# Fill of a cross-attention and feed-forward kernel: how the turned queries reach the score operand

## The edit

In the fill, for sequences 0 to 7, the turned queries no longer pass through the scratch buffers. Each 32-row block of `xT_hi` goes straight to its place in `qT`, four transfers of 64 KB for each of the two high copies, issued by SP behind the spreading of the keys. The low part goes in four transfers that ACT issues, ahead of its `reciprocal` and `exp` of the step. SP no longer waits for a write to DRAM there. From sequence 8 on nothing moves differently; only the counts that the waits compare with are shifted.

```diff
--- before.py
+++ after.py
@@ -161,6 +161,13 @@
         def quad(q):
             return 0 <= q < NQ
 
+
+        def hi_transfers(s):
+            return 2 * J * min(s // R + 1, 2) + 2 * max(s // R - 1, 0)
+
+        def lo_transfers(s):
+            return J * min(s // R + 1, 2) + max(s // R - 1, 0)
+
         def x_of(s):
             return x_t[s // R % XS][:, s % R, :]
 
@@ -189,15 +196,23 @@
                 sp.dma_start(lo_scratch[s % R], xT_lo[s % 2][:].bitcast(F32)).then_inc(qlo_out[s % 2], 16)
 
             def queries_hi_back(s):
-                sp.wait_ge(qhi_out[s % R], 16 * (s // R + 1))
+                sp.wait_ge(qhi_out[s % R], 16 * (s // R - 1))
                 for r in (0, 2):
                     sp.dma_start(qT[s % R][r * HD:(r + 1) * HD].rearrange("d j g t -> d j (g t)").bitcast(F32),
                                  hi_scratch[s % R].rearrange("(j d) c -> d j c", j=J)).then_inc(qhi_in[s % R], 16)
 
             def queries_lo_back(s):
-                sp.wait_ge(qlo_out[s % 2], 16 * (s // 2 + 1))
+                sp.wait_ge(qlo_out[s % 2], 16 * (s // 2 + 1 - R))
                 sp.dma_start(qT[s % R][HD:2 * HD].rearrange("d j g t -> d j (g t)").bitcast(F32),
                              lo_scratch[s % R].rearrange("(j d) c -> d j c", j=J)).then_inc(qlo_in[s % R], 16)
+
+            def queries_hi_direct(s, r):
+                sp.wait_ge(qhi_done, s + 1)
+                if s >= R:
+                    sp.wait_ge(sc_done, G * (s - R) + G)
+                for j in range(J):
+                    sp.dma_start(qT[s % R][r * HD:(r + 1) * HD, j].rearrange("d g t -> d (g t)").bitcast(F32),
+                                 xT_hi[s % R][j * HD:(j + 1) * HD, :].bitcast(F32)).then_inc(qhi_in[s % R], 16)
 
             def load_keys(s):
                 if s >= 2:
@@ -237,11 +252,9 @@
                 if j < R:
                     load_x(R + j)
                 if filled(j):
-                    queries_hi(j)
-                    queries_lo(j)
                     keys_spread(j)
-                    queries_hi_back(j)
-                    queries_lo_back(j)
+                    queries_hi_direct(j, 0)
+                    queries_hi_direct(j, 2)
                 if j < FILL:
                     load_keys(j + 2)
                 if j == 1:
@@ -395,6 +408,14 @@
                     act.wait_ge(sc_done, G * (s - R) + G)
                 nc.scalar.activation(xT_hi[s % R][:], q_bank_of(s)[:], ACT.Copy).then_inc(qhi_done, 1)
 
+            def queries_lo_direct(s):
+                act.wait_ge(qlo_done, s + 1)
+                if s >= R:
+                    act.wait_ge(sc_done, G * (s - R) + G)
+                for j in range(J):
+                    act.dma_start(qT[s % R][HD:2 * HD, j].rearrange("d g t -> d (g t)").bitcast(F32),
+                                  xT_lo[s % 2][j * HD:(j + 1) * HD, :].bitcast(F32)).then_inc(qlo_in[s % R], 16)
+
             def keys_hi(s):
                 act.wait_ge(kraw_in[s % 2], 16 * 3 * (s // 2 + 1))
                 if s >= R:
@@ -458,6 +479,8 @@
                     keys_hi(j + 1)
                 if first_quad(j - 6):
                     turned(j - 6)
+                if filled(j):
+                    queries_lo_direct(j)
                 if filled(j - 3):
                     reciprocal(j - 3)
                 if filled(j - 2):
@@ -577,8 +600,8 @@
             def scores(s, g):
                 i, t = s % R, G * s + g
                 if g == 0:
-                    pe.wait_ge(qhi_in[i], 16 * 2 * (s // R + 1))
-                    pe.wait_ge(qlo_in[i], 16 * (s // R + 1))
+                    pe.wait_ge(qhi_in[i], 16 * hi_transfers(s))
+                    pe.wait_ge(qlo_in[i], 16 * lo_transfers(s))
                     pe.wait_ge(neg_in[s % 2], 16 * (s // 2 + 1))
                     pe.wait_ge(klo_done, s + 1)
                 if t >= 2:
@@ -791,8 +814,10 @@
 
             def queries_lo(s):
                 dve.wait_ge(qhi_done, s + 1)
-                if s >= 2:
-                    dve.wait_ge(qlo_out[s % 2], 16 * (s // 2))
+                if filled(s - 2):
+                    dve.wait_ge(qlo_in[(s - 2) % R], 16 * lo_transfers(s - 2))
+                elif s >= 2:
+                    dve.wait_ge(qlo_out[s % 2], 16 * (s // 2 - R))
                 nc.vector.tensor_tensor(xT_lo[s % 2][:], q_bank_of(s)[:], xT_hi[s % R][:].bitcast(F32),
                                         ALU.subtract).then_inc(qlo_done, 1)
```

## What the kernel has to compute

```python
x = x + xattn(layernorm(x), ctx, ctx, Wc, bc)
x = x + ffn(layernorm(x), w_gating, w_linear)

def xattn(q, k, v, Wc, bc):      # 16 heads of 32, in 4 groups that share keys and values
    qh = q.reshape(b, s, 4, 4, 32).transpose(0, 2, 3, 1, 4)
    kh = k.reshape(b, s, 4, 32).transpose(0, 2, 1, 3)      # vh from v in the same way
    probs = softmax(einsum('bghsd,bgtd->bghst', qh, kh) / sqrt(32))
    out = einsum('bghst,bgtd->bghsd', probs, vh)           # put back to (b, s, 512)
    return out @ Wc.T + bc

def ffn(x, wg, wl):              # fp8 products, 2048 hidden features
    return qdot(gelu(qdot(x, wg[0])) * qdot(x, wg[1]), wl)
```

## Baseline

| | before |
|---|---|
| time, median of 3 runs | 1224.51 us (1224.13 to 1226.06) |
| profiled execution, its own time | 1224.66 us |
| span of the profiled execution | 1222.9 us |
| PE busy | 1172.4 us (96%) |
| DVE busy | 857.3 us (70%) |
| ACT busy | 609.9 us (50%) |
| POOL busy | 290.5 us (24%) |
| granted TensorE clock, mean | 0.994 of full speed |
| PE busy in the first four of 40 equal slices (30.6 us each) | 20%, 70%, 70%, 90% or more |

### One profiled run, no edit

One profiled execution on the slowest core, in us unless ns is written; L12 is line 12 of the kernel. 1 busy time (PEld: TensorE's weight loads), 2 busy tenths in 40 slices (PEclk: granted clock), 3 DMA queues, 4 the chain that ended last, 5 costly groups with the idle time before them and its releaser, 6 DMA issues.

```text
span 1222.9 us, 18610 instructions
## 1 busy us (share of the span) xinstructions
PE 1172.4 (96%) x5917; PEld 589.2 (48%) x5994; DVE 857.3 (70%) x1418; ACT 609.9 (50%) x1058; POOL 290.5 (24%) x405
## 2 busy tenths in 40 slices
PE   2779999999999999999999999999999999999998
PEld 1344545455454544545454454545545454454543
DVE  5777867677676777767677776777777677775532
ACT  1446455554636455554555545455464645545322
POOL 2245222122221223222122221212222222221100
PEclk9989999999999999999999999999999999999999
DMA  8979726355362533525354362535436263440000
GB/s 238 227 182 125 203 76 176 92 148 142 100 191 80 167 104 127 167 90 174 97 149 130 115 173 75 177 104 149 129 108 195 75 174 91 141 144 36 1 35 35
DMA packets 100161, 157.24 MB, mean 129 GB/s; under 512 B 15840, under 2 KB 27104, under 8 KB 99936
## 3 DMA queue, kind: packets, MB, share of 16 engines
q1 hardware_dynamic: 96800, 152.89, 42.8%
q0 software_dynamic: 3264, 3.15, 3.1%
HBM read 97.78 MB, written 50.33 MB: 121 GB/s over the span
## 4 chain that ended last, share of the span: by engine, by line
PE 90%; DMA 3%; SPq 3%; issue 1%; DVE 1%; ACT 1%; POOL 0%; ACTq 0%; DVEq 0%
PE bank L675 18%; PE bank L651 18%; PE bank L659 17%; PE bank L623 14%; PE bank L588 5%; PE bank L600 5%; PE bank L567 5%; PE bank L604 4%; PE bank L528 2%; DMA hi_scratch<-xT_hi 1%; PE bank L635 1%; DMA kraw<-in_ctx_turned 1%; SPq L206 1%; PE bank L575 1%; DMA lo_scratch<-xT_lo 1%
## 5 line engine op out<-in xcount | busy, mean ns | idle before, releaser
L445 ACT ACTIVATE gate<-bank 128x512 bf16<-128x512 f32 x256 | 151.9, 594 | 234.8 <-PE bank L651 233.4
L651 PE MATMUL bank<-xqT,wg 128*128 128x512 bf16 x990 | 257.1, 381 | 1.8
L659 PE MATMUL bank<-xqT,wg 128*128 128x512 bf16 x981 | 255.9, 379 | 1.5
L810 DVE TENSOR_REDUCE negmax<-bank 128x4 f32<-128x512 f32 x256 | 174.4, 690 | 115.0 <-PE bank L567 114.7
L675 PE MATMUL bank<-wl,act_raw 128*128 128x512 fp8e4 x1024 | 250.7, 381 | 0.0
L860 DVE TENSOR_TENSOR act_raw<-bank,gate 128x512 fp8e4<-128x512 f32 x256 | 174.6, 683 | 35.8 <-PE bank L659 28.6
L411 ACT ACTIVATE probs<-bank 128x512 f32<-128x512 f32 x256 | 139.9, 591 | 112.9 <-PE bank L588 112.2
L659 PEld LDWEIGHTS bank<-xqT,wg 128*128 128x128 fp8e4 x1024 | 99.0, 98 | 122.2 <-DVE act_raw L860 4.7
L322 POOL TENSOR_TENSOR attn_lo<-attn,attn_hi 128x512 fp32r<-128x512 f32 x64 | 81.8, 1278 | 303.3 <-ACT attn_hi L425 303.3
L675 PEld LDWEIGHTS bank<-wl,act_raw 128*128 128x128 fp8e4 x1024 | 86.5, 98 | 121.2 <-issue 38.1
L567 PE MATMUL bank<-kbd,xT_hi 128*128 128x512 f32 x256 | 131.9, 519 | 12.2 <-ACT xqT L438 5.8
(11 more groups left out here) (56 smaller groups left out, 1371.7 us busy)
## 6 DMA issues: line engine op xcount, KB each, us to landing
qT<-hi_scratch SPq DMA_DIRECT2D x128, 256.0 KB, 3.9
x_t<-in_x SPq DMA_DIRECT2D x64, 256.0 KB, 3.6
hi_scratch<-xT_hi SPq DMA_DIRECT2D x64, 256.0 KB, 2.0
lo_scratch<-xT_lo SPq DMA_DIRECT2D x64, 256.0 KB, 2.4
kbd<-kT SPq DMA_DIRECT2D x256, 64.0 KB, 3.0
qT<-lo_scratch SPq DMA_DIRECT2D x64, 256.0 KB, 3.4
out<-out_t SPq DMA_DIRECT2D x64, 256.0 KB, 2.0
kraw<-in_ctx_turned SPq DMA_DIRECT2D x192, 64.0 KB, 2.6
```

What stands on the lines that cost most here:

```text
L445: nc.scalar.activation(gate[t % 2][:], g_bank[t % 2][:], ACT.Gelu_apprx_tanh).then_inc(gelu_done, 1)
L651: mm = nc.tensor.matmul(g_bank[m % 2][:], wg8[:, m // 2, 0, c, m % 2 * P:(m % 2 + 1) * P], xqT[q % 2][:, c, :], start=(c == 0), stop=(c == ...
L659: mm = nc.tensor.matmul(f_bank[m % 2][:], wg8[:, m // 2, 1, c, m % 2 * P:(m % 2 + 1) * P], xqT[q % 2][:, c, :], start=(c == 0), stop=(c == ...
L810: nc.vector.tensor_reduce(negmax[s % 2][:].rearrange("p (j g) -> p g j", j=J)[:, g, :], b[:].rearrange("p (j t) -> p j t", j=J), AX.X, ALU ...
```

## Forecast, written ahead of the run

SP's list was taken to bound the fill: 25 us of waits off, 19 us of issues on, some 3 us off for keys, 2 us on for ACT, about 7 us off in sum; predicted 1217.5 us, range 1208.5 to 1224.5.

## Timing with the edit

About level: a run takes 0.16% more time than it did.

| | before | after |
|---|---|---|
| time, median of 20 runs each | 1225.63 us (1224.13 to 1228.16) | 1227.29 us (1225.02 to 1230.31) |
| ratio to before, 95% interval | | 1.0016 [1.0009, 1.0022] |
| span of the profiled execution | 1222.9 us | 1224.2 us |
| first product of the feed-forward part | 108.67 us | 110.03 us |

What follows compares the result with a forecast made beforehand.

Steps and rivals of the forecast that it cites:

- 25.4 us for the four waits: In the fill, SP stands still until query writes to DRAM land, in four steps; removing this gives back 25.4 us.
- 19 us of issues on: On SP's list in the fill, about 19 us of added issuing is charged, step 0's share being hidden.
- 3 us off for the keys: In the fill, about 4 MB less query traffic shortens the wait for the keys by some 3 us.
- 2 us on for ACT: ACT's four issues, some 2.5 us, fit its idle half of a step but delay some reciprocals; 2 us charged.
- a wait taken away on SP is a gain: In the fill, the chain of waits runs through SP, so its 25 us of removed waits count as time off.
- The price of the issues: On SP, eight query issues replace five: 5.0 us per step against about 2.2, 22 us more over eight steps.
- The part hidden in the first step: In step 0 the added issuing is hidden, as the spreading of keys no longer waits for the queries.
- What the fill gains or loses passes to the end about one for one: Behind the fill, after 108.67 us, PE is busy almost without a gap, so fill changes reach the end nearly whole.
- the strongest way to a loss: SP's list sets every step and ACT's issues delay five reciprocals, 2.5 us each: about 1230 us; slower given 0.12.

## Afterwards

### Why the prediction was wrong

The forecast was a gain of about 7 us, to 1217.5 us; the kernel became 1.7 us slower (ratio 1.0016 [1.0009, 1.0022]).

**The main cause.** SP issues its transfers one behind the other, and the change put about 24 us more of issuing on that list in the fill: 42.7 us for eight transfers per sequence, against 19.1 us for the write, write and three reads before. What it removed from the list was standing, about as much and not quite enough. SP had stood 10.8 us for writes and 3.7 us for the queries, which is gone, and 18.0 us for the row of maxima, of which 10.8 us are left. Up to the last row of maxima of the fill, SP's issues of all kinds grew from 66 to 90 us while its standing, with the small gaps between issues, fell from 37 to 14 us; that row left 1.4 us later (104.36 instead of 102.97 us), and the first product of the feed-forward part started 1.36 us later. What shows that the issues are the cause is a kernel with the same twelve transfers in which POOL issues four of SP's eight. It took 1222.63 us, 2.8 us less than before (ratio 0.9970 [0.9957, 0.9983]). In the other direction, with the high part direct but the low part left on SP, 49.8 us of issues stood on SP's list and the kernel took 1236.11 us, 10.9 us more than before, though SP waited for no write at all; part of that loss may be the 5.1 us for which SP stood for the low part before writing it.

How soon a copy lands does not order these kernels: the median was 4.1 us in the change and 3.3 (SP's) and 2.7 (POOL's) in the faster kernel, but 2.4 us in one with SP's eight issues moved later in the step, which was no faster than the change. Nor does the granted TensorE clock, which takes both of its levels, 1.2 and 2.4 GHz, in the fill: its mean over the first 105 us was 0.93 of full speed before, 0.95 after the change and 0.93 with POOL's issues. Before, the lowest of the stretches read was 69 to 84.3 us with 0.78, and there PE had first stood idle for 4.3 us.

**The step that failed: 25.4 us for the four waits.** The sum took the lengths of four pieces of the chain of waits, 4.14, 8.03, 8.25 and 5.00 us, as time in which SP stood still and which the change would give back. Such a piece runs from the issue of a transfer to its landing, and SP went on working in it. The timeline of SP in the kernel before shows it for the piece of 8.03 us that starts at 24.96 (start, length, line):

```profile
24.96 0.43 SPq L183 DMA_DIRECT2D hi_scratch<-xT_hi  x1
25.43 0.56 SPq L189 DMA_DIRECT2D lo_scratch<-xT_lo  x1
26.10 2.42 SPq L214 DMA_DIRECT2D kbd<-kT  x4
33.01 0.81 SPq L194 DMA_DIRECT2D qT<-hi_scratch  x2
```

SP issued until 28.52 us and stood for only 4.5 of the 8.03. Over the whole fill it stood 7.1 us for the high part and 3.7 for the low: 10.8 us. The term was mis-sized by 14.6 us, twice the forecast gain. With 10.8 in its place the forecast's own sum (10.8 us off, 19 us of issues on, 3 us off for the keys, 2 us on for ACT) comes to about 7 us slower: the right direction, and too much.

**A second error: that a wait taken away on SP is a gain.** With the reads back put behind the key loads in the kernel before, SP stood 3.5 us for writes instead of 10.8, and the time fell by only 1.3 us (ratio 0.9990 [0.9981, 0.9999]), while SP's waiting for the maxima rose from 18.0 to 22.4 us. That wait was in the trace before, was put at nothing in the forecast, and was the mark that SP was not the only bound of a step. It is also part of why 24 us of issues cost only 1.7 us in the end: 7.2 us of them went into that wait.

**What held.** The price of the issues: 22 us more were forecast and 23.6 measured. The part hidden in the first step: the spreading of keys started at 6.39 instead of 9.85 us. What the fill gains or loses passes to the end about one for one: 1.36 us in the fill, 1.3 us in the span. The shorter wait for the keys came, but not as a gain in time: a load of keys landed after 2.7 us (median) instead of 4.6, and ACT's idle time ahead of the keys fell from 30.4 to 20.9 us, yet ACT took up the last keys of the fill at 74.3 instead of 72.5 us.

**ACT's issues were charged too little, but did not decide it.** The forecast charged 2 us for ACT's four issues per step and saw the strongest way to a loss in them together with SP's longer list. ACT's 32 issues took 22.1 us in all, and 5.7 us of that stand in the chain of waits after. Yet with the low part alone direct, with all of ACT's issues ahead of the reciprocal, the kernel took 1223.28 us, faster than before (ratio 0.9984 [0.9974, 0.9993]): what leaves SP's list outweighs what ACT gets. With the whole change and ACT's issues moved behind the last exp of the step it took 1229.55 us, no faster than the change. What ACT's issues cost by themselves, with nothing else changed, was not measured.

**The order on SP's list.** With the eight issues moved behind the keys and the maxima the first score product started 2.6 us earlier and the time was still 1228.12 us. In its profiled execution (1230.48 us) the last spreading of keys came 4.9 us later (91.35 against 86.43 us), behind the eight issues. Both places that were tried delay something that a step needs.

The Trainium skill, on the page DMA: Bandwidth & Descriptors, section Rules for kernel authors, says that spreading DMAs over SP, ACT and GpSimd does not help bandwidth and only saves sequencer issue time. The runs agree, with SP's list as the one that saves the time: moving four issues per sequence from SP to POOL took 20.4 us of issues off SP's list and turned 1.7 us of loss into 2.8 us of gain, with about the same bytes moved at the same rate in the first 110 us (17.6 and 17.9 MB, 160 and 162 GB/s).

### What to carry to other kernels

A piece of the chain that is named after a transfer is its time from issue to landing, not the idle time of the engine that waits: read the idle time from that engine's own waits and timeline before crediting it. Before splitting one transfer into many, price the issues on the in-order list that will carry them, and look for how much that list already waits for something else, since that spare time can swallow a gain as well as a loss. Where the split is wanted, spread the issues over lists that have time left.

### What was not expected of the hardware

The cost of an issue did not follow the bytes. A tile-to-tile transfer of 64 KB took 0.59 us of SP (median of 64), a read of 256 KB from DRAM 0.43 us (median of 16), a load of 64 KB of keys 0.43 us; on POOL the tile-to-tile issue took 0.50 us.

Nor did the landing follow the bytes. In the first 110 us a 64 KB copy between tiles, issued by SP, landed after 4.1 us (median) and a 256 KB read of the high part from DRAM before the change after 4.9 us. The bytes moved in that stretch fell from 22.0 to 17.6 MB (200 to 160 GB/s), and the fill did not become shorter.
